# Window attention in a two-layer image network: the row-distance terms of two heads in one 32-column tile of the queries

## What was changed

The row terms of heads 2g and 2g+1 go into one tile of 32 columns: 12 of the even head in columns 0 to 11, 12 of the odd head in columns 16 to 27. Their weights have the same layout, and the marks of the odd heads' keys move by 16 partitions, so both heads read the same 32 rows. The row terms of a pair are therefore computed once and are wanted twice, on partitions 32 to 63 and 96 to 127. The 18 blocks of 32 columns a strip are packed into four groups of 32 matmuls and one of 16: 4.5 groups in place of 6. `store_queries` takes a bank apart into copies of 96 and of 32 partitions; the second copy of the row terms is a DMA from SBUF to SBUF on the sync engine's queue (two transfers a strip, issued after the fourth store) in all strips but the first, and apart from one block, which ScalarE copies. The scores of a strip wait for those transfers.

```diff
@@ -74,6 +74,11 @@
 NQW = 2 * WS + WS
+
+QG = 5
+Q_BLOCKS = ([[("q", p, g, 0), ("r", p, g, 0), ("q", p, g, 1), ("q", p, 2, g)] for p in range(2) for g in range(2)])
+Q_BLOCKS.insert(2, [("r", p, 2, half) for p in range(2) for half in range(2)])
+Q_SHARES = 2 * 16
 
...
@@ -471,12 +477,12 @@
 
-        def toeplitz(first, j, count):
-
-            head = factor[:, 0:1, first + j:first + j + 1]
+        def toeplitz(first, j, count, h=0, every=1):
+
+            head = factor[:, h:h + 1, first + j:first + j + 1]
             (rows, parts), (by_head, _), (step, _) = head.ap
             return bass.AP(tensor=head.tensor, offset=head.offset,
-                           ap=[[rows, parts], [step, WS], [by_head, NH], [step, count]])
+                           ap=[[rows, parts], [step, WS], [by_head * every, NH // every], [step, count]])
 
...
@@ -575,6 +581,15 @@
 
+            def share_queries(n, par):
+
+                sp.wait_ge(q_stored.sem, q_stored.at(n, 4))
+                sp.sem_inc(gate, 1)
+                sp.dma_start(queries[96:128, par, 0:NG:2, :, :], queries[32:64, par, 0:NG:2, :, :]
+                             ).then_inc(q_shared, 16)
+                sp.dma_start(queries[96:128, par, 1, 0:NW:2, :], queries[32:64, par, 1, 0:NW:2, :]
+                             ).then_inc(q_shared, 16)
+
             def load_residual(n):
...
@@ -644,6 +659,7 @@
                 if on.ahead:
+                    share_queries(n + 1, 1 - par)
                     load_values(n + 1, 0)
...
@@ -798,41 +814,47 @@
 
-                p, g = i // NG, i % NG
                 if n == 0:
                     if i == 1:
                         pe.wait_ge(k_stored.sem, k_stored.at(-1, 3))
                     if i >= 2:
                         pe.wait_ge(q_stored.sem, q_stored.at(0, i - 1))
                 elif i < 2:
-                    pe.wait_ge(v_stored.sem, v_stored.at(n, i + 1))
+                    pe.wait_ge(v_stored.sem, v_stored.at(n, 2 - i))
                 else:
                     pe.wait_ge(q_stored.sem, q_stored.at(n, i - 1))
-                if g == 0:
+                if i in (0, 2):
+                    half = i // 2 + 1
                     if n == 0:
                         pe.sem_inc(gate, 1)
-                        pe.wait_ge(xt_first, p + 1)
+                        pe.wait_ge(xt_first, half)
                         pe.sem_inc(gate, 1)
                         pe.wait_ge(wq_zeroed, 1)
                         pe.sem_inc(gate, 1)
-                        pe.wait_ge(wq_stored, 5)
+                        pe.wait_ge(wq_stored, 6)
                     else:
-                        pe.wait_ge(xt_ready.sem, xt_ready.at(n, p + 1))
-                dst = (work[1 - i % 2] if n else (score[1], misc)[i % 2])[:, :].rearrange("p (w y x) -> p w y x", y=WS, x=WS)
-                for j in range(WS):
-                    for e in range(2):
-                        mm(dst[64 * e:64 * e + 32, :, :, j], wq[0:PROW, p * WS + WS - 1 - j, 2 * g + e, :],
-                           xt[0:PROW, p, j, :, :], start=True, stop=True,
-                           skip_group_check=True, tile_position=(0, 64 * e))
-                        last = mm(dst[64 * e + 32:64 * e + 64, :, j, :], wq[0:PROW, 3 * WS - 1 - j, 2 * g + e, :],
-                                  xr[0:PROW, p, j, :, :], start=True, stop=True,
-                                  skip_group_check=True, tile_position=(0, 64 * e + 32))
+                        pe.wait_ge(xt_ready.sem, xt_ready.at(n, half))
+                dst = (work[i % 2] if n else (score[1], misc)[i % 2])[:, :].rearrange("p (w y x) -> p w y x", y=WS, x=WS)
+                for j in range(WS // 2 if i == 2 else WS):
+                    for b, (kind, p, g, e) in enumerate(Q_BLOCKS[i]):
+                        rows = slice(32 * b, 32 * b + 32)
+                        if kind == "q":
+                            last = mm(dst[rows, :, :, j], wq[0:PROW, p * WS + WS - 1 - j, 2 * g + e, :],
+                                      xt[0:PROW, p, j, :, :], start=True, stop=True,
+                                      skip_group_check=True, tile_position=(0, 32 * b))
+                        else:
+                            y = j + e * WS // 2
+                            last = mm(dst[rows, :, y, :], wq[0:PROW, 3 * WS - 1 - y, 2 * g, :],
+                                      xr[0:PROW, p, y, :, :], start=True, stop=True,
+                                      skip_group_check=True, tile_position=(0, 32 * b))
                 last.then_inc(q_ready.sem, 1)
 
             def scores(n, p, par):
 
                 if p == 0:
-                    pe.wait_ge(q_stored.sem, q_stored.at(n, 6))
+                    pe.wait_ge(q_stored.sem, q_stored.at(n, QG))
+                    if n > 0:
+                        pe.wait_ge(q_shared, n * Q_SHARES)
                     pe.wait_ge(k_loaded[0], n * K_LOADS + K_LOADS)
...
@@ -987,11 +1009,9 @@
                         weigh(n, 4)
+                    if p == 6:
                         if ahead:
                             make_queries(n + 1, 4)
-                    if p == 6:
-                        if ahead:
-                            make_queries(n + 1, 5)
                         if b1:
...
@@ -1354,8 +1373,9 @@
                     scale=scale).then_inc(wq_stored, 1)
-                run(wq[0:PROW, 2 * WS:3 * WS, :, 0:KW], toeplitz(REL_H, 0, KW), ACT.Copy,
-                    scale=scale).then_inc(wq_stored, 1)
+                for e in range(2):
+                    run(wq[0:PROW, 2 * WS:3 * WS, 0:NH:2, DH * e:DH * e + KW], toeplitz(REL_H, 0, KW, e, 2), ACT.Copy,
+                        scale=scale).then_inc(wq_stored, 1)
 
...
@@ -1417,11 +1437,21 @@
 
-                p, g = i // NG, i % NG
+                made = (work[i % 2] if n else (score[1], misc)[i % 2])[:, :].rearrange("p (w t) -> p w t", t=64)
                 act.wait_ge(q_ready.sem, q_ready.at(n, i + 1))
-                run(queries[:, par, g, p:NW:2, :],
-                    (work[1 - i % 2] if n else (score[1], misc)[i % 2])[:, :].rearrange("p (w t) -> p w t", t=64),
-                    ACT.Copy).then_inc(q_stored.sem, 1)
+                for b, (kind, p, g, e) in enumerate(Q_BLOCKS[i]):
+                    block = made[32 * b:32 * b + 32, :, :]
+                    if i == 2:
+                        for row in (32, 96) if n == 0 else (32,):
+                            last = run(queries[row:row + 32, par, g, p:NW:2, 32 * e:32 * e + 32],
+                                       block[:, :, 32 * e:32 * e + 32], ACT.Copy)
+                    elif b == 0:
+                        run(queries[0:96, par, g, p:NW:2, :], made[0:96, :, :], ACT.Copy)
+                    elif b == 3:
+                        last = run(queries[64 * e:64 * e + 32, par, g, p:NW:2, :], block, ACT.Copy)
+                    elif kind == "r" and (n == 0 or i == 4):
+                        run(queries[96:128, par, g, p:NW:2, :], block, ACT.Copy)
+                last.then_inc(q_stored.sem, 1)
 
...
@@ -1466,10 +1496,8 @@
                             store_values(n + 1, 1)
-                    if p in (2, 3) and ahead:
+                    if p in (2, 3, 4) and ahead:
                         store_queries(n + 1, p - 2, 1 - par)
-                    if p == 4 and ahead:
-                        store_queries(n + 1, 2, 1 - par)
                     if p == 5:
...
@@ -1477,11 +1505,9 @@
                         heads(n, 0)
+                    if p == 6:
                         if ahead:
                             store_queries(n + 1, 4, 1 - par)
-                    if p == 6:
-                        if ahead:
-                            store_queries(n + 1, 5, 1 - par)
                         if b1:
...
@@ -2550,7 +2576,7 @@
         for i in range(KW):
-            marks[base + 32 + i, i // RG, :, i % RG] = 1.0
+            marks[base + 32 + base // 64 * DH + i, i // RG, :, i % RG] = 1.0
     k["marks"] = marks.reshape(128, STRIP)
...
```

More of the change, by code:

```diff
@@ L360, in build @@
         v_loaded = [semaphore("v_loaded0"), semaphore("v_loaded1")]
-        q_ready = signal("q_ready", 6)
-        q_stored = signal("q_stored", 6)
+        q_ready = signal("q_ready", QG)
+        q_stored = signal("q_stored", QG)
+        q_shared = semaphore("q_shared")
         s_ready = signal("s_ready", TILES)
@@ L764, in flip_x @@
                     pe.wait_ge(x_normed.sem, x_normed.at(n, 1))
+                    pe.wait_ge(q_stored.sem, q_stored.at(n - 1, 4))
+                if u == 1:
                     pe.wait_ge(q_stored.sem, q_stored.at(n - 1, 5))
-                if u == 1:
-                    pe.wait_ge(q_stored.sem, q_stored.at(n - 1, 6))
                 if u == 2:
@@ L1315, in _ @@
             make_queries(0, 3)
-            make_queries(0, 4)
             flip_x_early(1, 1)
             flip_x_early(1, 2)
-            make_queries(0, 5)
+            make_queries(0, 4)
             pe.wait_ge(setup_dve, 1)
@@ L1674, in _ @@
```

(6 more changed lines are left out.)

## What the kernel has to compute

```python
qs = qs * SCALE
attn = jnp.einsum('bqd,bkd->bqk', qs, ks)
attn = attn + rel_pos_emb(qs, rel_height, rel_width)   # 12 column terms + 12 row terms of each query
attn = jax.nn.softmax(attn, axis=-1)
out = jnp.einsum('bqk,bkd->bqd', attn, vs)
...
```

## Baseline

| | |
|---|---|
| median of 3 runs | 924.89 us (921.08 to 934.6) |
| profiled execution | 917.27 us, span of its slowest core 915.2 us (cores 903.5 to 915.2) |
| mean granted TensorE clock of that core | 0.941 of full speed |
| PE busy | 820.9 us (90%), 17297 matmuls |
| DVE (VectorE) busy | 692.1 us (76%) |
| ACT (ScalarE) busy | 548.4 us (60%) |
| POOL (GpSimd) busy | 398.2 us (44%) |
| chain that ended last | PE 73%, DVE 14%, issue 5%, ACT 3% |
| query matmuls, L824 and L827 | 5760 in all, 8% and 2% of the chain |

### Its profile

How to read it: one execution, slowest core, us unless ns; L and a number is a source line. 1 busy time by engine, 2 the same in 40 slices (tenths; PEclk the granted TensorE clock), 3 DMA queues, 4 the chain that set the end, 5 groups by cost and what they waited for, 6 DMA issues and landing times.

```text
span 915.2 us, 42178 instructions; the slowest of 8 cores (903.5 to 915.2 us)
## 1 busy us (share of the span) xinstructions
PE 820.9 (90%) x17297; PEld 670.8 (73%) x17297; DVE 692.1 (76%) x2024; ACT 548.4 (60%) x1109; POOL 398.2 (44%) x799
## 2 busy tenths in 40 slices
PE   7789999999999999998999999999977995777674
PEld 7668888887887878887888887878766994344343
DVE  5356786868678687875788786878975696899995
ACT  3334466564746556572746656565553772599996
POOL 3232445646264455636263564634324000445551
PEclk9799999999999999997999999999996997788976
DMA  3564443645355252535345343433318030256644
GB/s 91 69 113 85 80 96 85 119 87 112 68 107 117 59 123 61 116 69 89 76 109 117 67 122 67 118 83 72 83 66 301 1 107 1 86 139 156 156 105 87
DMA packets 113394, 88.42 MB, mean 97 GB/s; under 512 B 86842, under 2 KB 96550, under 8 KB 113206
## 3 DMA queue, kind: packets, MB, share of 16 engines
q1 hardware_dynamic: 110758, 79.45, 37.4%
q0 software_dynamic: 2448, 6.29, 4.2%
HBM read 43.24 MB, written 32.50 MB: 83 GB/s over the span
## 4 chain that ended last, share of the span: by engine, by line
PE 73%; DVE 14%; issue 5%; ACT 3%; SPq 2%; DMA 2%; POOL 1%; POOLq 0%; ACTq 0%; DVEq 0%
PE scores_x L848 12%; PE flipped L867 10%; PE pv L893 9%; PE banks L824 8%; PE pv L887 4%; PE banks L783 3%; PE flipped L1061 3%; PE misc L924 3%; PE banks L794 3%; PE banks L827 2%; PE banks L772 2%; DVE bn_w L2113 2%; PE flipped L1072 2%; PE banks L1186 1%; PE flipped L870 1%
## 5 line engine op out<-in xcount | busy, mean ns | idle before, releaser
L1869 DVE TENSOR_REDUCE maxes<-scores_x 128x6 f32<-128x864 f32 x124 | 129.7, 1046 | 71.7 <-PE scores_x L848 71.4
L1436 ACT ACTIVATE probs<-flipped 128x384 f32<-128x384 f32 x128 | 62.3, 487 | 134.4 <-PE flipped L867 134.4
L848 PE MATMUL scores_x<-keys,queries 64*64 64x144 f32 x2976 | 126.9, 296 | 9.3 <-issue 5.5
L1877 DVE TENSOR_TENSOR shifted<-scores_x,maxes 128x768 f32<-128x768 f32 x124 | 117.5, 947 | 0.0
L867 PE MATMUL flipped<-ident,shifted 128*128 128x128 f32 x768 | 112.0, 282 | 5.9 <-issue 4.3
L893 PE MATMUL pv<-vmain,probs 128*64 128x17 f32 x3072 | 107.4, 208 | 2.8 <-issue 2.8
L848 PEld LDWEIGHTS scores_x<-keys,queries 64*64 64x64 f32 x2976 | 91.4, 135 | 24.3 <-issue 19.8
L893 PEld LDWEIGHTS pv<-vmain,probs 128*64 128x64 f32 x3072 | 105.3, 139 | 3.1 <-issue 3.1
L827 PE MATMUL banks<-xr,wq 97*32 97x64 f32 x2880 | 102.3, 222 | 2.3 <-issue 2.2
L824 PE MATMUL banks<-xt,wq 97*32 97x64 f32 x2880 | 102.2, 222 | 0.7 <-issue 0.7
L867 PEld LDWEIGHTS flipped<-ident,shifted 128*128 128x128 f32 x768 | 83.6, 142 | 22.9 <-issue 21.1
(11 more groups left out here) (298 smaller groups left out, 1923.1 us busy)
## 6 DMA issues: line engine op xcount, KB each, us to landing
vmain<-v_kept SPq DMA_DIRECT2D x96, 102.0 KB, 2.3
v_kept<-v_new SPq DMA_DIRECT2D x16, 408.0 KB
xn_kept<-xn SPq DMA_DIRECT2D x16, 388.0 KB
x_tok<-tok_dram SPq DMA_DIRECT2D x16, 384.0 KB, 3.9
x_kept<-x SPq DMA_DIRECT2D x16, 384.0 KB
x_new<-x_dram SPq DMA_DIRECT2D x14, 409.2 KB
keys<-kst SPq DMA_DIRECT2D x96, 53.2 KB
queries<-xn_kept SPq DMA_DIRECT2D x13, 388.0 KB, 5.5
```

Source lines behind the costliest of these rows:

```text
L848: last = mm(scored(n, p)[64 * j:64 * j + 64, e, g * NKEY:(g + 1) * NKEY], queries[64 * e:64 * e + 64, par, g, w, :], keys[64 * e:64 * e + ...
L1436: run(probs[:, p % 2, 0:NG, :].rearrange("p i n -> p (i n)"), flipped[:, 0, 0:NG * 128], ACT.Exp).then_inc(exp_ready.sem, 1)
L1869: V.tensor_reduce(maxes[:, p % 2, :, :], sc, AX.X, ALU.max).then_inc(max_ready.sem, 1)
L1877: V.tensor_tensor(shifted[:, p % 2, :, :].rearrange("p (e g) k -> p e g k", e=2), sc[:, :, :, 0:MAIN], maxes[:, p % 2, :, :, None].to_broa ...
```

## Expected

TensorE was taken to bound the kernel where the change acts. Saved 23 + 1 us, less 5 for ScalarE copies and 4 for the first strip, gave 15 us off 924.89: 910 us, 8 times in 10 between 898 and 924.

## Measured

Run time went up by 3.6%.

The kernel became slower: 955.94 us (median of 4 runs) against 923.75 us, a ratio of 1.036 (95% interval 1.032 to 1.041). Some executions of a program run in a slower state, in which the cores of one die have a lower granted clock; the ratios leave these out, so a median can differ a little from its ratio. The profiled execution took 959.31 us, the span of its slowest core 957.5 us.

What follows compares the result with a forecast made beforehand.

Steps and rivals of the forecast that it cites:

- What binds: Where the change acts, TensorE bounds the kernel: inside a strip its waits chain without a gap, 1.03 us per 32-matmul group.
- The saving of 24 us: 1.5 groups (48 matmuls, 1.54 us) fewer in each of 15 strips: 23 us, plus about 1 us for the lower clock.
- ScalarE's added copies: Query stores grow from 3.6 to 7.0 us a strip; expected PE waits 0.2 to 0.5 us a strip, 3 to 7 us.
- The first strip: PE waits for the query stores there; they grow from 3.6 us to about 10 us, costing about 4 us more.
- The landing of the shared rows: DMA starts after the fourth store, needed some 6 us later by the next strip's scores; expected in time, narrowly.
- the other side: DMA landing gates next scores or delays value loads, 2 us in each of 15 strips: 940 us; slower by over 2%, 0.09.

## Looking back

### Why the prediction was wrong

The forecast was 910 us, faster, in a range of 898 to 924; the kernel took 955.94 us against 923.75. Point by point:

- **What binds: right.** TensorE works without a gap in the steps that make queries, and one group of 32 matmuls costs it 1.03 us. The step that lost one group fell from 6.07 to 5.02 us.
- **The saving of 24 us: right.** With the shared-row transfer left out and one copy a group on ScalarE, the kernel takes 0.970 of the time before (0.961 to 0.978), 20 to 36 us less. Those ScalarE copies are also a little lighter than before the change, so the saving of the matmuls alone may be slightly below that.
- **ScalarE's added copies, put at 3 to 7 us: the mechanism right, the size too small.** The number of copies and their durations were as forecast (nine of 587 to 593 ns and four of 377 ns a strip, 6.8 us). But with them in place, and still without the transfer, the ratio is 0.988 and not 0.970, which is about 17 us (6 to 27 by the intervals; 10.5 us between the two profiled executions). The last store of a strip grows to 1.8 us, the next feed-forward copies on ScalarE start later, VectorE takes them later, and TensorE waits 0.7 to 1.2 us, mostly 0.83, before the scores of step 1 in 13 strips.
- **The first strip, put at 4 us for TensorE's waits for the query stores: did not happen.** The stores did grow, from 3.6 to 10.2 us of ScalarE time, but in the kernel before ScalarE had stood idle for 7 us between them, so there was room: the last store ended at 36.6 us instead of 37.1, and the first scores started at 36.7 us instead of 37.2.
- **The landing of the shared rows, forecast to be in time, narrowly: right, and the wrong question.** The larger transfer landed 3.0 us after its issue (median), with 6.4 us to go from issue to the scores that need it, and no scores stood waiting for it. Even when it was issued 3 us nearer to its reader there was no gap.
- **The step that failed:** the delay of what stands behind the transfer on the sync engine got no term in the sum. It was named only as the other side, as 2 us of delayed value loads in each of 15 strips, with 940 us; that placed it in the right queue, but the values were not what hurt. The runs put 4.2 points of the time on it, by way of the keys, GpSimd and VectorE.

**The main cause.** The sync engine works through its transfers in order and waits for the fourth query store before it issues the shared rows. The value and key loads behind it start 6 to 7 us later against the strip. GpSimd begins a strip with a copy that waits for those keys (idle 15.1 us a strip before it, 10.7 before the change), so its gather, about 5 us of copies, runs later and falls on four VectorE adds with two SBUF operands each: twice a strip y gets its bias and x gets y. The y adds take 893 ns on average instead of 355, the x adds 934 instead of 558: 2 x (0.54 + 0.38) = 1.8 us a strip over all strips, more in the middle ones. VectorE is full at that point (busy 7.20 of 7.46 us), so TensorE waits 1.2 to 3.4 us before the scores of step 3 in 13 strips, 34.4 us in all. After such a wait the granted clock is lower (0.50 for some 3 us behind a wait of 2.06 us; 0.900 over the span against 0.941), which is how PE could be busy 4 us longer with 1536 matmuls fewer.

Three runs carry this. The kernel before with nothing but such a wait on the sync engine took 971.62 us (ratio 1.047). The changed kernel with its gather ahead of the copy that waits for keys, and the sync engine as late as ever, took 918.91 us (0.997), with y adds of 355 ns. The changed kernel with the value loads issued ahead of the transfer took 916.35 us (0.994). In ratios, taken as if they added up: matmuls -3.0 points, split copies +1.8, a transfer in a harmless place +0.6 (0.994 - 0.988, within the intervals), and its actual place +4.2 (1.036 - 0.994).

How the loss divides into waiting and a lower clock is told by the profiled executions, with the same 15761 matmuls in each. Against the kernel with the value loads ahead (span 912.1 us, PE busy 810.2, waits before the scores 20.8), the changed kernel (957.5, 825.2 and 51.7) has 31 us more of waits and 15 us more of busy time; against the first profile of the kernel with the gather ahead (909.0, 797.4, 30.6) it has 21 and 28. So a third to over a half of the loss is matmuls that run longer.

Why adds slow down beside the gather is told by the Trainium skill, "SBUF — State Buffer", section "Who interferes with whom": a VectorE instruction with two SBUF inputs contends with a GpSimd instruction that reads SBUF, since its second input comes by a read interface that both share. The traces agree: y adds of 893 ns with the gather beside them, 354 or 355 without. The same section says that VectorE instructions with at most one SBUF input outside certain modes stay clear. Here too the trace agrees: a product of the same 128x384 elements, with one input in PSUM, ran beside the gather's copies in 0.56 us, its usual time, while the x add 2 us later took 1.85 us.

What stays open: the waiting part and the clock part of the loss differ between the profiled executions, and no run held the clock fixed. The 17 us of the split copies are 10.5 us in the profiled executions, nearly all of it waits; the rest was not traced.

### What to carry to other kernels

A transfer that waits for a late event delays everything issued behind it on the same engine (6 to 7 us here), so price the readers of the queue's other transfers, down to the engine that starts its strip on one of them, and not only the landing of the new one. When an engine off the critical path moves by a few microseconds, look at what the bottleneck's feeder does at that time: here the gather of GpSimd against VectorE's two-operand adds. A ScalarE copy over 32 partitions costs as much as one over 128 (592 against 597 ns), so splitting an eviction by partitions is paid per piece.

### What the hardware showed beyond the forecast

- Two-operand SBUF adds on VectorE became several times longer beside GpSimd's copies: an x add of 0.56 us took 1.85 us, while four GpSimd copies in a row began and went on with their 0.40 to 0.64 us, and a y add of 0.355 us took up to 1.83 us.
- The wait alone, with no work added, cost 4.7%. In the profiled execution the span grew by 55.4 us: TensorE's waits before the scores by 34.9 us (44.2 against 9.3), and its busy time by 21.6 us (842.5 against 820.9 for the same 17297 matmuls), at a mean granted clock of 0.909 against 0.941.
